# Storing a dense tensor-train matrix with the third output index outermost in every 512 columns

## The chip, the cores and the metric

The kernel runs on one core of a Trainium2 chip. The time is that of one execution on the device, in microseconds (us), as a median over runs. TensorE is PE in the profile, its weight loads PEld, VectorE DVE, ScalarE ACT, GpSimd POOL and SyncE SP.

## The reference

The input `x` is 8192 samples of 8 channels by 16 by 16, that is 2048 numbers each. Four residual layers follow one another; the change touches the first.

```
# layer 0: a tensor-train operator, cores [1,8,8,8], [8,16,16,8], [8,16,16,1] (rank, n_out, m_in, rank)
x = x + tt_matvec([core0, core1, core2], group_norm(x)) + bias
# layer 1: 3x3 convolution, batch norm over all samples, relu
x = x + relu(batch_norm(conv3x3(group_norm(x))))
# layer 2: two rounds of 7x7 Gaussian blurs of a mask and its square, then a threshold
x = x + (refine(group_norm(x)) > 0.5)
# layer 3: as layer 1
x = x + relu(batch_norm(conv3x3(group_norm(x))))
```

The three cores of layer 0 multiply out to one dense 2048 x 2048 matrix: entry (m0 m1 m2, n0 n1 n2) is the sum over the two ranks of core0[n0, m0] core1[n1, m1] core2[n2, m2]. The m indices are those of the input, the n indices those of the output, and n2 is the fastest in the order of the output's 2048 features.

## The kernel before

The 8192 samples are 64 tiles of 128. Everything is unrolled or looped by hand in each engine's own program, with semaphores between engines; there is no scheduler. The program has these stages, and a barrier of all engines stands between them:

1. The identity and the convolution's matrix are built.
2. `build_tt_matrix` multiplies the cores out into the dense matrix, once. It is kept in SBUF as a high and a low fp16 half, `w_hi` and `w_lo` (trace names `tt_hi` and `tt_lo`), of 16 blocks (k = m0 and the upper bit of m1) by 2048 output features.
3. `pass_1` takes the 64 tiles through layer 0 and the convolution of layer 1.
4. Batch norm factors; `pass_2` (relu, the blurs in fp32, the convolution of layer 3); batch norm factors; `pass_3`.

**Stage 2.** Cores 0 and 1 are first contracted to `a` (`a_hi`, `a_lo`: for each partition 8 channels m0 by 128 columns (n0 n1)), and core 2 is spread on a diagonal to `d` (`d_hi`, `d_lo`). Then 64 steps follow. In a step TensorE fills one PSUM bank of 512 fp32 columns with high x high + low x high + high x low; ScalarE rounds the bank into `w_hi` (line 194 of before); VectorE subtracts that from the bank and writes the rest into `w_lo` (line 218). There are 8 banks in a ring: TensorE may refill a bank when VectorE has finished with it (`lo_done`), ScalarE waits for `w_bank`, and VectorE for `hi_done`. A step of before is one n2 and one half q of the channels m0, and `place` gives where it goes:

```
v = w.rearrange("p (m g) (n k) -> p m g n k", g=2, k=W)
return v[:, 4 * q:4 * q + 4, mh, :, n2]
```

so that successive elements of the bank land 16 fp16 elements, 32 bytes, apart.

**Pass 1, tile by tile.** The 2048 output features are 4 groups (n of `tt`) of 512. `tt(t, n)` accumulates 16 blocks x 3 products, 48 matmuls with 512 columns of `w_hi` or `w_lo` as moving data, into one of two banks `tt_ps[n % 2]` (trace name `p_tt`, line 519). `residual(t, g)` on VectorE scales the bank, adds the tile and the bias and writes `x1` (line 602), then takes the statistics of the group. `tt(t, n)` waits until `residual(t, n - 2)` has freed its bank. TensorE's program for a slot is: tt 1 to 3 of tile t, transposes of tile t+1's normalised input, the convolution of tile t-1 (line 540), tt 0 of tile t+1, transposes of tile t.

Of the kernel before, what the change touches and what calls it, by code (L numbers as in the profile page):

```python
# [24 lines left out]
ALU = mybir.AluOpType  # L25
# [3 lines left out]
C, H, W = 8, 16, 16  # L29
HW = H * W  # L30
FEAT = C * HW
CH = C * H
GROUPS = 4
GF = FEAT // GROUPS
# [5 lines left out]
TT_SCALE = 64.0  # L40
TT_PART_SCALE = 64.0
# [9 lines left out]
class Tile:  # L51
# [14 lines left out]
    def place(self, ring):  # L66
        return self.base % ring


def need(engine, semaphore, value):  # L70

    if not isinstance(value, int) or value > 0:
        engine.wait_ge(semaphore, value)
# [41 lines left out]
def build_tt_matrix(nc, core0, core1, core2, diag, w_hi, w_lo):  # L115

    half = H // 2
    with ExitStack() as ctx:
        def sb(name, shape, dt=F32):
            return ctx.enter_context(nc.sbuf_tensor(name, shape, dt))

        def sem(name):
            return ctx.enter_context(nc.semaphore(name))

        c0 = sb("tt_c0", [RANK, C, C])
        c1 = sb("tt_c1", [RANK, H, H, RANK])  # L130
        c2 = sb("tt_c2", [P, W, W])
        c2_hi, c2_lo = sb("tt_c2_hi", [P, W, W], F16), sb("tt_c2_lo", [P, W, W], F16)
        dg = sb("tt_diag", [P, 2, half])
        a_hi, a_lo = sb("tt_a_hi", [P, C, C, H], F16), sb("tt_a_lo", [P, C, C, H], F16)
        d_hi = sb("tt_d_hi", [P, 2, W, half, W], F16)
        d_lo = sb("tt_d_lo", [P, 2, W, half, W], F16)
        ps = [ctx.enter_context(nc.psum_tensor(f"tt_ps{i}", [P, BANK], F32)) for i in range(8)]
        cores_in, diag_in = sem("tt_cores_in"), sem("tt_diag_in")
        a_banks = sem("tt_a_banks")
        a_hi_done, a_done = sem("tt_a_hi_done"), sem("tt_a_done")  # L140
        c2_hi_done, c2_lo_done = sem("tt_c2_hi_done"), sem("tt_c2_lo_done")
        d_done = sem("tt_d_done")
        w_bank = sem("tt_w_bank")
        hi_done, lo_done = sem("tt_hi_done"), sem("tt_lo_done")
        block = ctx.enter_context(nc.Block())
        steps = [(mh, n2, q) for mh in range(2) for n2 in range(W) for q in range(2)]

        def a_bank(g):

            return ps[g][:].rearrange("p (a m n) -> p m n a", a=8, m=C)  # L150

        def place(w, mh, n2, q):

            v = w.rearrange("p (m g) (n k) -> p m g n k", g=2, k=W)
            return v[:, 4 * q:4 * q + 4, mh, :, n2]

        @block.sync
        def _(sp):
            sp.dma_start(c0[:], core0).then_inc(cores_in, 16)
            sp.dma_start(c1[:], core1).then_inc(cores_in, 16)  # L160
            for m1 in range(H):
                sp.dma_start(c2[RANK * m1:RANK * m1 + RANK], core2[:, :, :, 0]).then_inc(diag_in, 16)
            sp.dma_start(dg[:].rearrange("p a b -> p (a b)"), diag).then_inc(diag_in, 16)

        @block.tensor
        def _(pe):
            pe.wait_ge(cores_in, 32)
            for n1 in range(H):

                last = nc.tensor.matmul(ps[n1 // 8][:, 64 * (n1 % 8):64 * (n1 % 8) + 64],  # L170
                                        c1[:, n1].rearrange("r m s -> r (m s)"),
                                        c0[:].rearrange("r m n -> r (m n)"), start=True, stop=True)
                if n1 % 8 == 7:
                    last.then_inc(a_banks, 1)
            pe.wait_ge(a_done, 2)
            for i, (mh, n2, q) in enumerate(steps):
                if n2 == 0 and q == 0:
                    pe.wait_ge(d_done, 2 * mh + 2)
                if i >= 8:
                    pe.wait_ge(lo_done, i - 7)  # L180
                for v, (a, d) in enumerate(((a_hi, d_hi), (a_lo, d_hi), (a_hi, d_lo))):
                    last = nc.tensor.matmul(ps[i % 8][:], d[:, mh, n2].rearrange("p a b -> p (a b)"),
                                            a[:, 4 * q:4 * q + 4].rearrange("p m a b -> p (m a b)"),
                                            start=(v == 0), stop=(v == 2))
                last.then_inc(w_bank, 1)

        @block.scalar
        def _(act):
            for g in range(2):
                act.wait_ge(a_banks, g + 1)  # L190
                nc.scalar.activation(a_hi[:, :, :, 8 * g:8 * g + 8], a_bank(g), ACT.Copy, scale=TT_PART_SCALE).then_inc(a_hi_done, 1)
            for i, (mh, n2, q) in enumerate(steps):
                act.wait_ge(w_bank, i + 1)
                nc.scalar.activation(place(w_hi, mh, n2, q), ps[i % 8][:].rearrange("p (m n) -> p m n", m=4),
                                     ACT.Copy, scale=TT_SCALE / TT_PART_SCALE ** 2).then_inc(hi_done, 1)

        @block.vector
        def _(dve):
            def spread(d, c2, mh):

                return dve.tensor_tensor(d[:, mh], c2[:].unsqueeze(2).broadcast_to([P, W, half, W]),
                                         dg[:, mh].unsqueeze(1).unsqueeze(3).broadcast_to([P, W, half, W]), ALU.mult)

            dve.wait_ge(diag_in, 16 * (H + 1))
            dve.tensor_scalar(c2_hi[:], c2[:], TT_PART_SCALE, None, ALU.mult).then_inc(c2_hi_done, 1)
            dve.wait_ge(c2_hi_done, 1)
            dve.scalar_tensor_tensor(c2_lo[:], c2[:], TT_PART_SCALE, c2_hi[:], ALU.mult, ALU.subtract).then_inc(c2_lo_done, 1)
            for g in range(2):
                dve.wait_ge(a_hi_done, g + 1)
                dve.scalar_tensor_tensor(a_lo[:, :, :, 8 * g:8 * g + 8], a_bank(g), TT_PART_SCALE,  # L210
                                         a_hi[:, :, :, 8 * g:8 * g + 8], ALU.mult, ALU.subtract).then_inc(a_done, 1)
            dve.wait_ge(c2_lo_done, 1)
            for mh in range(2):
                spread(d_hi, c2_hi, mh).then_inc(d_done, 1)
                spread(d_lo, c2_lo, mh).then_inc(d_done, 1)
            for i, (mh, n2, q) in enumerate(steps):
                dve.wait_ge(hi_done, i + 1)
                dve.scalar_tensor_tensor(place(w_lo, mh, n2, q), ps[i % 8][:].rearrange("p (m n) -> p m n", m=4),
                                         TT_SCALE / TT_PART_SCALE ** 2, place(w_hi, mh, n2, q), ALU.mult, ALU.subtract).then_inc(lo_done, 1)


def build_conv_matrix(nc, layer, lin_w, shift, c_hi, c_lo):
# [153 lines left out]
def pass_1(nc, tiles, x, tt_bias, w_hi, w_lo, c_hi, c_lo, ident, x1_out_d, y1_out_d, stats_d):  # L376


    with ExitStack() as ctx:
        def sb(name, shape, dt=F32):  # L380
            return ctx.enter_context(nc.sbuf_tensor(name, shape, dt))
# [4 lines left out]
        xs = sb("p1_x", [P, 2, FEAT])  # L386
        xhat = sb("p1_xhat", [P, FEAT])
        x1 = sb("p1_x1", [P, FEAT])
# [18 lines left out]
        tt_ps = [ctx.enter_context(nc.psum_tensor(f"p1_tt{i}", [P, BANK], F32)) for i in range(2)]  # L407
# [31 lines left out]
        def group(ap, g):  # L439
            return ap[:, GF * g:GF * g + GF]  # L440
# [137 lines left out]
        def _(dve):  # L578
# [17 lines left out]
            def residual(t, g):  # L596

                if g == 0:
                    dve.wait_ge(x_biased, t.times(1, 1))
                    need(dve, x1_stored, t.times(16))  # L600
                dve.wait_ge(tt_done, t.times(4, g + 1))
                dve.scalar_tensor_tensor(group(x1[:], g), tt_ps[g % 2][:], 1.0 / TT_SCALE, group(xs[:, t.place(2)], g),  # L602
                                         ALU.mult, ALU.add).then_inc(x1_done, 1)
                dve.wait_ge(x1_done, t.times(4, g + 1))
                dve.bn_stats(x1_st[:, g, :], group(x1[:], g))
                dve.drain()
                dve.bn_aggr(x1_mv[:, g, :], x1_st[:, g, :]).then_inc(x1_moments, 1)  # L607
# [14 lines left out]
            def slot(t):  # L622
# [3 lines left out]
                if cur:  # L626
                    residual(t, 1)
                if nxt:
                    norm_x(t + 1)
                if cur:  # L630
                    residual(t, 2)
                    norm_x1(t, 1)
                    residual(t, 3)
                    norm_x1(t, 2)
# [673 lines left out]
```

## Time and profile before

| | us |
|---|---|
| median of 3 runs | 6724.09 (6722.78 to 6724.12) |
| profiled execution, its own time | 6721.14 |
| its span, first to last instruction | 6719.3 |
| PE busy | 5994.8 (89%) |
| PEld busy | 3250.1 (48%) |
| DVE busy | 3701.8 (55%) |
| ACT busy | 2731.7 (41%) |
| POOL busy | 1417.2 (21%) |

Busy times are sums over stages with different limits. Line numbers are those of the kernel before. A timeline row is start, length, engine, line, operation, output, inputs, shapes and count; the length of a row is the recorded length of the instruction, and where instructions overlap in an engine's pipeline, the distance of two starts (here: the pitch) is shorter than it. In a group of rows, a line's busy time is followed by the mean length of one in ns and by the idle time of its engine ahead of it with what ended it. A row of the windows view is the window, its length, the busy time and (x count) of PE, PEld, DVE, ACT and POOL, the granted TensorE clock as a share of 2.4 GHz, the DMA share and GB/s.

### The profile page before, as it was taken

To read this page: it belongs to the slowest core of one execution; us is meant where nothing else is said; L and a number is where in the kernel's file an instruction comes from. 1 tells how busy PE (TensorE), PEld (TensorE's weight loads), DVE (VectorE), ACT (ScalarE), POOL (GpSimd) and SP (SyncE) were. 2 spreads that over 40 slices of the span, in tenths; PEclk is the share of its full clock that TensorE was granted. 3 is DMA by queue.
4 is the path that set the end of the run, shared out by engine and by line. 5 is a ranking of instruction groups with operands and counts; after the bars stand their busy time and mean duration, and the time that the engine had idled before them with its cause. 6 is when DMAs were issued, how large, how long until landed. Compare 5 with 4: busy or idle time off the path is not lost. (4 is left out here: it accounts for less than half of the span.)

```text
span 6719.3 us, 86528 instructions
## 1 busy us (share of the span) xinstructions
PE 5994.8 (89%) x30184; PEld 3250.1 (48%) x30184; DVE 3701.8 (55%) x6989; ACT 2731.7 (41%) x4163; POOL 1417.2 (21%) x1615
## 2 busy tenths in 40 slices
PE   5899999999999999999995999999999999998000
PEld 1455555555555555555552555555555555554000
DVE  8333333334333333333333888888888888886333
ACT  8111111111111111111113777777777777774677
POOL 0211111111111111111111333333333333331000
PEclk6999999999999999999997999999999999999555
DMA  0111111111111111111112323232323232321899
GB/s 2 51 69 65 58 58 58 57 73 61 58 58 57 60 73 58 58 57 58 64 64 95 106 103 114 101 113 103 112 101 113 103 111 101 113 99 70 366 425 408
DMA packets 117742, 683.92 MB, mean 102 GB/s; under 512 B 30728, under 2 KB 35080, under 8 KB 35336
## 3 DMA queue, kind: packets, MB, share of 16 engines
q1 hardware_dynamic: 117392, 679.48, 27.1%
q8 instruction: 192, 3.15, 0.2%
q14 instruction: 158, 1.29, 0.1%
HBM read 340.74 MB, written 338.69 MB: 101 GB/s over the span
## 5 line engine op out<-in xcount | busy, mean ns | idle before, releaser
L519 PE MATMUL p_tt<-tt_hi,p_xT_hi 128*128 128x512 f16 x4096 | 1552.5, 379 | 21.2 <-issue 20.0
L519 PE MATMUL p_tt<-tt_lo,p_xT_hi 128*128 128x512 f16 x4096 | 1552.4, 379 | 0.0
L519 PE MATMUL p_tt<-tt_hi,p_xT_lo 128*128 128x512 f16 x4096 | 1552.4, 379 | 0.0
L602 DVE SCALAR_TENSOR_TENSOR p_x<-p_tt,p_x 128x512 f32<-128x512 f32 x256 | 177.1, 692 | 1746.4 <-PE p_tt L519 1746.4
L846 PE MATMUL p_f<-p_mask,p_blur 128*128 128x512 f32 x2048 | 966.3, 594 | 1.0 <-ACT p_fsq L940 1.0
L852 PE MATMUL p_q<-p_sq,p_blur 128*128 128x512 f32 x2048 | 962.4, 592 | 1.6 <-ACT p_sq L956 1.6
L560 ACT ACTIVATE p_xT_hi<-p_tr 128x512 f16<-128x512 f32 x256 | 132.6, 602 | 1992.1 <-PE p_tr L509 1992.1
L519 PEld LDWEIGHTS p_tt<-tt_hi,p_xT_hi 128*128 128x128 f16 x4096 | 400.9, 98 | 493.0 <-issue 24.0
L519 PEld LDWEIGHTS p_tt<-tt_hi,p_xT_lo 128*128 128x128 f16 x4096 | 400.8, 98 | 483.2
L519 PEld LDWEIGHTS p_tt<-tt_lo,p_xT_hi 128*128 128x128 f16 x4096 | 400.8, 98 | 469.7
L852 PEld LDWEIGHTS p_q<-p_sq,p_blur 128*128 128x128 f32 x2048 | 389.0, 190 | 491.8 <-issue 472.6
L808 POOL TENSOR_TENSOR p_mask<-p_mask,p_step 128x512 f32<-128x512 f32 x256 | 326.9, 1278 | 1350.5 <-DVE p_step L1072 1348.8
L481 POOL TENSOR_TENSOR p_x_var<-p_x_mv,p_eps 128x1 f32<-128x1 f32 x256 | 76.5, 299 | 2453.1 <-DVE p_x_mv L607 2453.1
L846 PEld LDWEIGHTS p_f<-p_mask,p_blur 128*128 128x128 f32 x2048 | 374.5, 190 | 400.2 <-issue 398.4
L1072 DVE SCALAR_TENSOR_TENSOR p_step<-p_weight,p_step 128x512 f32<-128x512 f32 x512 | 340.1, 685 | 178.1 <-ACT p_weight L947 177.8
L940 ACT ACTIVATE p_fsq<-p_f 128x512 f32<-128x512 f32 x512 | 304.5, 595 | 308.4 <-PE p_f L846 291.0
L1194 ACT ACTIVATE p_relu<-p_y,offset,factor 128x256 f32<-128x256 f32 x512 | 370.2, 807 | 143.7 <-DMA p_y<-y_rows 143.7
L967 ACT ACTIVATE p_relu<-p_y,offset,factor 128x256 f32<-128x256 f32 x512 | 391.5, 828 | 60.5 <-DMA p_y<-y_rows 55.6
L572 ACT ACTIVATE p_x1T_hi<-p_tr 128x512 f16<-128x512 f32 x256 | 132.2, 602 | 644.3 <-PE p_tr L509 644.3
L540 PE MATMUL p_cv<-conv_lo,p_x1T_hi 128*128 128x256 f16 (+2 forms) x1408 | 380.7, 277 | 0.0
L540 PE MATMUL p_cv<-conv_hi,p_x1T_hi 128*128 128x256 f16 (+2 forms) x1408 | 370.8, 277 | 2.3 <-DVE p_x1T_lo L619 2.3
L540 PE MATMUL p_cv<-conv_hi,p_x1T_lo 128*128 128x256 f16 (+2 forms) x1408 | 370.8, 277 | 0.0
(123 smaller groups left out, 9204.4 us busy)
## 6 DMA issues: line engine op xcount, KB each, us to landing
x_rows<-p_x SPq DMA_DIRECT2D x128, 1024.0 KB, 5.3
y_rows<-p_y SPq DMA_DIRECT2D x128, 1024.0 KB, 3.9
p_y<-y_rows SPq DMA_DIRECT2D x128, 1024.0 KB, 7.0
p_x<-x_rows SPq DMA_DIRECT2D x128, 1024.0 KB, 7.3
p_x<-in_x_dram SPq DMA_DIRECT2D x64, 1024.0 KB, 6.8
out_dram<-p_relu SPq DMA_DIRECT2D x64, 1024.0 KB, 9.1
y_stats<-p_y_st SPq DMA_DIRECT2D x128, 24.0 KB, 1.5
p_bias<-in_L_conv_bias_dram SPq DMA_DIRECT2D x1, 1024.0 KB, 4.6
```

What stands on the lines that cost most here:

```text
L519: last = nc.tensor.matmul(tt_ps[n % 2][:], a[:, k, :], group(b[:, k, :], n), start=(k == 0 and i == 0), stop=(k == BLOCKS - 1 and i == 2))
L540: last = nc.tensor.matmul(cv_ps[n % 2][:, o:o + P * (j1 - j0)], a[:, w_in, :], b[:, P * j0:P * j1], start=(i == 0 and v == 0), stop=(i == ...
L560: act.activation(xT_hi[:, 4 * j:4 * j + 4, :], tr_ps[j][:].rearrange("p (k b) -> p k b", k=4), ACT.Copy).then_inc(tr0_hi, 1)
L572: act.activation(x1T_hi[:, 4 * j:4 * j + 4, :], tr_ps[j][:].rearrange("p (k b) -> p k b", k=4), ACT.Copy).then_inc(tr1_hi, 1)
L602: dve.scalar_tensor_tensor(group(x1[:], g), tt_ps[g % 2][:], 1.0 / TT_SCALE, group(xs[:, t.place(2)], g), ALU.mult, ALU.add).then_inc(x1_d ...
L808: pool.tensor_tensor(m, m, step[:, u, :], ALU.add).then_inc(mask_done, 1)
L846: last = nc.tensor.matmul(f_ps[o][:], blur[:, h, P * o:P * o + P], flat(part(mask, t.place(2), cg, h)), start=(h == 0), stop=(h == 1))
L852: last = nc.tensor.matmul(q_ps[o][:], blur[:, h, P * o:P * o + P], flat(part(sq, it, cg, h)), start=(h == 0), stop=(h == 1))
L940: act.activation(fsq[:, u % 4, :], f_ps[o][:], ACT.Square).then_inc(fsq_done, 1)
L967: return act.activation(relu[:, HW * c:HW * c + HW].rearrange("b (h w) -> b h w", w=W), ys[:, t.place(2), :, H * c:H * c + H].rearrange("b ...
L1072: dve.scalar_tensor_tensor(step[:, u, :], weight[:, u % 4, :], 1.0, step[:, u, :], ALU.min, ALU.mult).then_inc(step_done, 1)
L1194: last = act.activation(relu[:, t.place(4), HW * c:HW * c + HW].rearrange("b (h w) -> b h w", w=W), ys[:, t.place(4), :, H * c:H * c + H]. ...
```

## The change

Inside each group of 512 output columns, the matrix's columns are put in another order: third output index n2 outermost, then the 32 pairs (n0 n1) of the group. A step of the build becomes two successive n2 (`pair`) for one column group g and all 8 channels m0. There are still 64 steps, of one bank of 512 columns. `place` now takes 64 neighbouring columns of 8 blocks. TensorE fills a bank with two sets of three matmuls of 256 columns each in place of three of 512; their moving data and their place in the bank are 8 runs of 32 elements. In pass 1 `residual` undoes the order as it reads the bank: successive elements come from PSUM addresses 32 fp32 apart, 16 of them in a row. The matmuls of pass 1, their operands' shapes, the semaphores and the order of all other work are as before.

```diff
--- before.py
+++ after.py
@@ -143,16 +143,21 @@
         w_bank = sem("tt_w_bank")
         hi_done, lo_done = sem("tt_hi_done"), sem("tt_lo_done")
         block = ctx.enter_context(nc.Block())
-        steps = [(mh, n2, q) for mh in range(2) for n2 in range(W) for q in range(2)]
+        cols = CH // GROUPS
+        steps = [(mh, pair, g) for mh in range(2) for pair in range(W // 2) for g in range(GROUPS)]
 
         def a_bank(g):
 
             return ps[g][:].rearrange("p (a m n) -> p m n a", a=8, m=C)
 
-        def place(w, mh, n2, q):
-
-            v = w.rearrange("p (m g) (n k) -> p m g n k", g=2, k=W)
-            return v[:, 4 * q:4 * q + 4, mh, :, n2]
+        def place(w, mh, pair, g):
+
+            v = w.rearrange("p (m h) f -> p m h f", h=2)
+            at = GF * g + 2 * cols * pair
+            return v[:, :, mh, at:at + 2 * cols]
+
+        def bank(i):
+            return ps[i % 8][:].rearrange("p (m r) -> p m r", m=C)
 
         @block.sync
         def _(sp):
@@ -173,15 +178,17 @@
                 if n1 % 8 == 7:
                     last.then_inc(a_banks, 1)
             pe.wait_ge(a_done, 2)
-            for i, (mh, n2, q) in enumerate(steps):
-                if n2 == 0 and q == 0:
+            for i, (mh, pair, g) in enumerate(steps):
+                if pair == 0 and g == 0:
                     pe.wait_ge(d_done, 2 * mh + 2)
                 if i >= 8:
                     pe.wait_ge(lo_done, i - 7)
-                for v, (a, d) in enumerate(((a_hi, d_hi), (a_lo, d_hi), (a_hi, d_lo))):
-                    last = nc.tensor.matmul(ps[i % 8][:], d[:, mh, n2].rearrange("p a b -> p (a b)"),
-                                            a[:, 4 * q:4 * q + 4].rearrange("p m a b -> p (m a b)"),
-                                            start=(v == 0), stop=(v == 2))
+                for n in range(2):
+                    for v, (a, d) in enumerate(((a_hi, d_hi), (a_lo, d_hi), (a_hi, d_lo))):
+                        last = nc.tensor.matmul(bank(i)[:, :, cols * n:cols * n + cols],
+                                                d[:, mh, 2 * pair + n].rearrange("p a b -> p (a b)"),
+                                                a[:].rearrange("p m a b -> p m (a b)")[:, :, cols * g:cols * g + cols],
+                                                start=(n == 0 and v == 0), stop=(n == 1 and v == 2), skip_group_check=True)
                 last.then_inc(w_bank, 1)
 
         @block.scalar
@@ -189,9 +196,9 @@
             for g in range(2):
                 act.wait_ge(a_banks, g + 1)
                 nc.scalar.activation(a_hi[:, :, :, 8 * g:8 * g + 8], a_bank(g), ACT.Copy, scale=TT_PART_SCALE).then_inc(a_hi_done, 1)
-            for i, (mh, n2, q) in enumerate(steps):
+            for i, (mh, pair, g) in enumerate(steps):
                 act.wait_ge(w_bank, i + 1)
-                nc.scalar.activation(place(w_hi, mh, n2, q), ps[i % 8][:].rearrange("p (m n) -> p m n", m=4),
+                nc.scalar.activation(place(w_hi, mh, pair, g), bank(i),
                                      ACT.Copy, scale=TT_SCALE / TT_PART_SCALE ** 2).then_inc(hi_done, 1)
 
         @block.vector
@@ -213,10 +220,10 @@
             for mh in range(2):
                 spread(d_hi, c2_hi, mh).then_inc(d_done, 1)
                 spread(d_lo, c2_lo, mh).then_inc(d_done, 1)
-            for i, (mh, n2, q) in enumerate(steps):
+            for i, (mh, pair, g) in enumerate(steps):
                 dve.wait_ge(hi_done, i + 1)
-                dve.scalar_tensor_tensor(place(w_lo, mh, n2, q), ps[i % 8][:].rearrange("p (m n) -> p m n", m=4),
-                                         TT_SCALE / TT_PART_SCALE ** 2, place(w_hi, mh, n2, q), ALU.mult, ALU.subtract).then_inc(lo_done, 1)
+                dve.scalar_tensor_tensor(place(w_lo, mh, pair, g), bank(i),
+                                         TT_SCALE / TT_PART_SCALE ** 2, place(w_hi, mh, pair, g), ALU.mult, ALU.subtract).then_inc(lo_done, 1)
 
 
 def build_conv_matrix(nc, layer, lin_w, shift, c_hi, c_lo):
@@ -599,7 +606,9 @@
                     dve.wait_ge(x_biased, t.times(1, 1))
                     need(dve, x1_stored, t.times(16))
                 dve.wait_ge(tt_done, t.times(4, g + 1))
-                dve.scalar_tensor_tensor(group(x1[:], g), tt_ps[g % 2][:], 1.0 / TT_SCALE, group(xs[:, t.place(2)], g),
+                dve.scalar_tensor_tensor(group(x1[:], g).rearrange("p (n k) -> p n k", k=W),
+                                         tt_ps[g % 2][:].rearrange("p (k n) -> p n k", k=W), 1.0 / TT_SCALE,
+                                         group(xs[:, t.place(2)], g).rearrange("p (n k) -> p n k", k=W),
                                          ALU.mult, ALU.add).then_inc(x1_done, 1)
                 dve.wait_ge(x1_done, t.times(4, g + 1))
                 dve.bn_stats(x1_st[:, g, :], group(x1[:], g))
```

On TensorE, at the start of stage 2's 64 steps (each row is one matmul, with the bank it writes and what it waits for): before,

```order
L182 MATMUL tt_ps0<-tt_a_hi,tt_d_hi 128x512 [waits tt_d_done,tt_a_done]
L182 MATMUL tt_ps0<-tt_a_lo,tt_d_hi 128x512
L182 MATMUL tt_ps0<-tt_a_hi,tt_d_lo 128x512
L182 MATMUL tt_ps1<-tt_a_hi,tt_d_hi 128x512
L182 MATMUL tt_ps1<-tt_a_lo,tt_d_hi 128x512
L182 MATMUL tt_ps1<-tt_a_hi,tt_d_lo 128x512
```

and in the changed kernel,

```order
L188 MATMUL tt_ps0<-tt_a_hi,tt_d_hi 128x8x32 [waits tt_d_done,tt_a_done]
L188 MATMUL tt_ps0<-tt_a_lo,tt_d_hi 128x8x32
L188 MATMUL tt_ps0<-tt_a_hi,tt_d_lo 128x8x32
L188 MATMUL tt_ps0<-tt_a_hi,tt_d_hi 128x8x32
L188 MATMUL tt_ps0<-tt_a_lo,tt_d_hi 128x8x32
L188 MATMUL tt_ps0<-tt_a_hi,tt_d_lo 128x8x32
L188 MATMUL tt_ps1<-tt_a_hi,tt_d_hi 128x8x32
```

Bank 0 takes six matmuls of 8 x 32 columns where it took three of 512, and bank 1 follows.

On ScalarE, the whole of stage 2 up to the barrier behind it (the last row), before with -, changed with +:

```order
-L191 ACT_TABLE_LOAD
-L191 ACTIVATE tt_a_hi<-tt_ps 128x64x8 x2
-L194 ACTIVATE tt_hi<-tt_ps 128x4x128 x64
+L198 ACT_TABLE_LOAD
+L198 ACTIVATE tt_a_hi<-tt_ps 128x64x8 x2
+L201 ACTIVATE tt_hi<-tt_ps 128x8x64 x64
 L122 UNCONDITIONAL_BRANCH
```

The order stays; each of the 64 writes goes from 4 x 128 single elements to 8 runs of 64. VectorE's 64 rows of line 218 (225) change in the same way.

## Rows read from the trace of the kernel before

**Rows 1.** Busy time by window, from the windows view.

```profile
29.00:33.00 4.00, 3.98 (x10) 1.50 (x11) 4.00 (x2) 2.50 (x2) 0.00 (x0) 1.00 0.00 0
60.00:100.00 40.00, 26.65 (x56) 5.24 (x55) 40.00 (x19) 40.00 (x20) 0.00 (x0) 0.50 0.00 0
...
200.00:3575.00 3375.00, 3351.52 (x18497) 1794.65 (x18495) 1283.14 (x2792) 414.54 (x763) 585.95 (x701) 1.00 0.16 60
```

**Rows 2.** Groups of instructions by line and shape, from 0 to 170 us.

```profile
L194 ACT ACTIVATE tt_hi<-tt_ps 128x512 f16<-128x512 f32 x64 | 139.4, 2902 | 6.7 <-PE tt_ps L182 6.7
L218 DVE SCALAR_TENSOR_TENSOR tt_lo<-tt_ps,tt_hi 128x512 f16<-128x512 f32 x63 | 137.3, 2630 | 0.0
...
L182 PE MATMUL tt_ps<-tt_a_hi,tt_d_hi 128*128 128x512 f16 x64 | 37.4, 584 | 46.3 <-DVE tt_lo L218 40.4 <-DVE tt_d_lo L201 5.9
```

**Rows 3.** Timeline where the 64 steps begin.

```profile
29.02 0.59 PE L182 MATMUL tt_ps<-tt_a_hi,tt_d_hi 128*128 128x512 f16 x1 [5.91 <-DVE tt_d_lo L201]
...
30.50 4.57 ACT L194 ACTIVATE tt_hi<-tt_ps 128x512 f16<-128x512 f32 x2 [6.75 <-PE tt_ps L182]
...
32.38 7.04 ACT L194 ACTIVATE tt_hi<-tt_ps 128x512 f16<-128x512 f32 x3
...
33.12 0.38 PE L182 MATMUL tt_ps<-tt_a_lo,tt_d_hi 128*128 128x512 f16 x1
...
33.20 2.39 DVE L218 SCALAR_TENSOR_TENSOR tt_lo<-tt_ps,tt_hi 128x512 f16<-128x512 f32 x1
```

**Rows 4.** Timeline from the last steps to pass 1's first transposes and evictions.

```profile
167.94 4.67 DVE L218 SCALAR_TENSOR_TENSOR tt_lo<-tt_ps,tt_hi 128x512 f16<-128x512 f32 x2
...
172.88 0.35 SPq L444 DMA_DIRECT2D p_bias<-in_L_conv_bias_dram  x1
...
186.45 3.67 PE L509 MATMUL p_tr<-ident,p_xhat 128*128 128x128 f32 x16 [29.44 <-DVE p_xhat L592]
...
187.60 0.60 ACT L560 ACTIVATE p_xT_hi<-p_tr 128x512 f16<-128x512 f32 x1 [17.68 <-PE p_tr L509]
188.23 0.69 DVE L619 TENSOR_TENSOR p_xT_lo<-p_tr,p_xT_hi 128x512 f16<-128x512 f32 x1 [1.84 <-ACT p_xT_hi L560]
```

**Rows 5.** Timeline of the evictions of `a`, bank 1, and what follows.

```profile
23.16 0.60 ACT L191 ACTIVATE tt_a_hi<-tt_ps 128x512 f16<-128x512 f32 x1 [2.82 <-PE tt_ps L170]
23.79 0.69 DVE L210 SCALAR_TENSOR_TENSOR tt_a_lo<-tt_ps,tt_a_hi 128x512 f16<-128x512 f32 x1 [1.92 <-ACT tt_a_hi L191]
24.39 2.28 DVE L201 TENSOR_TENSOR tt_d_hi<-tt_c_hi,tt_diag 128x2048 f16<-128x2048 f16 x1
```

**Rows 6.** Timeline pieces: back-to-back evictions in pass 1 (ACT), pass 2 (DVE).

```profile
1037.84 2.06 ACT L572 ACTIVATE p_x1T_hi<-p_tr 128x512 f16<-128x512 f32 x4 [10.21 <-PE p_tr L509]
...
5001.39 0.68 DVE L1062 SCALAR_TENSOR_TENSOR p_step<-p_f,p_mask 128x512 f32<-128x512 f32 x1
5001.99 0.68 DVE L1065 SCALAR_TENSOR_TENSOR p_var<-p_q,p_fsq 128x512 f32<-128x512 f32 x1
```

**Rows 7.** Timeline of PE: first row of a convolution's 66 matmuls; first behind them.

```profile
279.44 0.27 PE L540 MATMUL p_cv<-conv_hi,p_x1T_hi 128*128 128x256 f16 x1
...
286.96 0.38 PE L519 MATMUL p_tt<-tt_hi,p_xT_hi 128*128 128x512 f16 x1
```

**Rows 8.** Windows around pass 1's last matmul (columns as in Rows 1).

```profile
3575.00:3576.00 1.00, 0.39 (x4) 0.10 (x2) 0.00 (x0) 0.57 (x1) 0.00 (x0) 1.00 0.00 0
...
3580.00:3582.00 2.00, 0.00 (x0) 0.00 (x0) 0.00 (x0) 0.00 (x0) 0.25 (x2) 0.50 0.00 0
```

**Rows 9.** Pass 1: group of line 602, two timeline rows, PE's waits 200-3560 us.

```profile
L602 DVE SCALAR_TENSOR_TENSOR p_x<-p_tt,p_x 128x512 f32<-128x512 f32 x256 | 177.1, 692 | 1746.4 <-PE p_tt L519 1746.4
...
1019.78 2.48 DVE L619 TENSOR_TENSOR p_xT_lo<-p_tr,p_xT_hi 128x512 f16<-128x512 f32 x4
...
1026.83 0.38 PE L519 MATMUL p_tt<-tt_hi,p_xT_hi 128*128 128x512 f16 x1
...
PE p_tt L519 <- DVE p_xT_lo L619: 1.1, 1, 1.1
```

## Prediction, made before the changed kernel had run

> **What bounds the kernel now.** I read the windows view first, then the groups of the first 170 us, then the timeline at the edges of stage 2, and last pass 1's waits. The windows show two different regimes. From 200 to 3575 us TensorE is busy for 3351.5 of 3375 us at the full clock, with VectorE at 1283 us: pass 1 belongs to TensorE. From 60 to 100 us VectorE and ScalarE are both busy all the time, and TensorE runs at half of its clock [rows 1]. That is stage 2. It spends about 143 us on only 64 banks, from the first matmul at 29.02 us [rows 3] to VectorE's last write, which ends at 167.94 + 4.67 = 172.61 us [rows 4]. The two write groups explain it: 2902 ns recorded for a write on ScalarE, 2630 ns on VectorE, and TensorE idle for 40.4 us ahead of the first matmuls of the steps, because VectorE's write has not freed the bank [rows 2]. The recorded lengths overlap. The pitch is the better number: VectorE starts its first write at 33.20 us and ends the 64th at 172.61, so 139.4/64 = 2.18 us each. Everything after is a chain with no slack: the barrier, the loads of bias and x at 172.88, statistics, and transposes at 186.45 us, 13.84 us behind the end of stage 2 [rows 4]. So each microsecond taken from stage 2 comes off the whole time.
>
> **What a write costs, and why.** ScalarE's first write starts at 30.50, its second at 32.38 us, and VectorE's first write only begins at 33.20 [rows 3]. So ScalarE alone already takes 1.88 us a bank: neither the other engine nor a wait makes this slow. What is special in it is the address pattern, single fp16 elements 32 bytes apart. The nearest row with another pattern is the eviction of `a`: the same operations and sizes, fp32 from PSUM to fp16 in SBUF, but in runs of 8 elements (16 bytes), and it takes 0.60 us on ScalarE and 0.69 us on VectorE [rows 5]. The new writes have runs of 64 elements, longer still. I price them as these rows. Back to back, four evictions of ScalarE take 2.06 us, a pitch of (2.06 - 0.60)/3 = 0.49 us, and two three-operand instructions of VectorE that read PSUM start 0.60 us apart [rows 6].
>
> **The change part by part.**
>
> *Writes (64 on each engine).* From a pitch of 2.18 us to 0.49 (ScalarE) and 0.60 (VectorE). If instructions did not overlap across the semaphores between the engines, VectorE would need 0.69 us, its recorded length.
>
> *TensorE in stage 2.* It goes from 192 matmuls of 512 columns to 384 of 256. The columns are the same. The convolution of pass 1 has such matmuls: 66 of them with 17,664 columns go from 279.44 to 286.96 us, 7.52 us or 0.426 ns a column, so 0.109 us for 256 columns, weight loads hidden [rows 7]. A step is 6 x 0.109 = 0.654 us. That is just above VectorE's 0.60: with fast writes TensorE becomes the bound of stage 2, and by little. No row shows a matmul whose moving data or output has runs of 32. Its cost lies between nothing and, by the only stride penalty that the trace shows, some 3 to 4 times (2.18 against 0.60). I take nothing, because 32 elements in a run are nearer to the 8-element runs that cost nothing.
>
> *The clock.* TensorE starts stage 2 at half clock: ten matmuls are done between 29.02 and 33.12 us [rows 1, 3]. The same columns will take the same time after the change, so by 33.12 us 3.33 steps are done in both. In before the waits for VectorE then bring the clock down, to 0.50 in the window from 60 us [rows 1]. In the changed kernel TensorE has work all the time, as in pass 1, where it keeps 1.00, so I take full clock for the rest. VectorE starts at 33.20 us as now and has 3 banks waiting for it, hence it doesn't hold TensorE: with 8 banks, step 8 begins near 36.2 us and needs the bank that VectorE frees at about 33.9.
>
> *The end of stage 2.* TensorE: 33.12 + 60.67 x 0.654 = 72.80 us, and the last matmul's results some 0.2 us later. Then one write on each engine; in pass 1 the same pair takes 188.23 + 0.69 - 187.60 = 1.32 us from ScalarE's start to VectorE's end [rows 4]. Stage 2 ends at 74.3 us, against 172.61: **98.3 us less**. With VectorE at 0.69 us it would be bound by VectorE, 33.2 + 64 x 0.69 = 77.4 us, and 95.2 us less.
>
> *Start of pass 1.* The transposes at 186.45 take 3.67 us, at half clock. After pass 1 the clock is 1.00 at 3575 us, when TensorE stops, and 0.50 from 3580 [rows 8]. The new pause between stage 2 and the transposes is 74.3 + 13.8 - 73.0, about 15 us, much longer than those 5. So the transposes stay at half clock, and nothing is won; if not, they take about half, 1.8 us less.
>
> *The residual in pass 1 (256 instructions).* It reads PSUM with a stride of 32 fp32. Line 210 already reads PSUM with a stride of 64 fp32 between successive elements, and takes 0.69 us [rows 5], the same as the contiguous 692 ns of line 602 [rows 9]. I take nothing. The bound above is again the strided write's 2.18 us, 1.5 us more each. The cover for it is large: VectorE sits idle 1746 us ahead of line 602, 6.8 us each. What is late next is line 619, whose first bank is ready at 1019.78 + 0.69 = 1020.5 us, while TensorE comes to it at 1026.83 [rows 9]; the residual can grow by over 6 us before TensorE waits. Only on the last tile is 1.5 us bare.
>
> The Trainium skill has a rule that speaks against this part: in "Advanced Engine Details and Errata", section "PSUM Cachelines", a PSUM line is 8 bytes (two fp32), any non-contiguous pattern there slows matmuls significantly, and every two successive elements should be neighbours. The matmuls' new outputs, 32 neighbours in a run, keep that rule and lose nothing by it. The residual's reads break it, each element on a line of its own, but for VectorE the trace disagrees, with 0.69 us at a stride of 64. By the rule carried over to VectorE the sum would still be the same but for the last tile.
>
> **Sum.** 98.3 us off the profiled execution's 6721.14 gives 6622.8. The median of before stands 2.95 us above that execution, so I predict 6724.09 - 98.3 = **6625.8 us**. What can be told from no change is about 0.2%, 13.4 us.
>
> **Rivals.**
>
> *TensorE's steps take twice as long (7%).* Either the runs of 32 halve the rate of matmuls, or short waits keep the clock at half. For it: TensorE would be the bound of stage 2, so all of it counts, the patterns are in no row, and the clock did fall in this very loop [rows 1]. Against: the clock fell there while TensorE had work a third of the time. Price: 33.12 + 60.67 x 1.31 = 112.6, end at 114.1 us, 58.5 us less, 6665.6 us.
>
> *One engine's step lies between, 0.70 to 0.97 us (9%).* The two writers and TensorE share PSUM and SBUF more tightly than in any row. In before, ScalarE's pitch went from 1.88 alone to 2.18 with VectorE beside it, 15% more. Up to 0.97 us: 33.12 + 60.67 x 0.97 + 1.5 = 93.5 us, 79 us less, 6645 us.
>
> *The writes stay slow (2%).* If it were not the 32-byte stride but the distance of blocks or the number of rows, nothing would change: 6724 us. Rows 5 speak against it.
>
> *Slower (3%).* The residual's scattered PSUM reads disturb TensorE's writes into the other bank. Line 210 ran while TensorE was hardly working, so no row excludes it. Each of 256 residuals would have to cost TensorE 98.3/256 = 0.38 us for no gain at all, and 0.44 us of its 0.69 for 0.2% slower. Contiguous reads cost it nothing visible: TensorE waits in pass 1 for VectorE's results 1.1 us in all [rows 9]. At 0.5 us each it would be 128 - 98.3 = 30 us slower, 6754 us.
>
> *The forecast (79%).* Stage 2 shortens by 95 to 98.3 us, with up to 1.8 us more from the clock and 1.3 us of spread of the runs: 6622 to 6631.
>
> **How the numbers follow.** The forecast's own range holds 79%. Taking in the case between gives 88% and reaches 6645; I put the range at 6620 to 6645. It leaves the doubled step, the writes that stay slow and the slower case outside. Faster by over 0.2%: 79 + 9 + 7 = 95%; within 0.2%: 2%; slower: 3%.
>
> **What the changed profile would show.** The writes to `w_hi` and `w_lo` at about 0.60 and 0.69 us each. VectorE's last of them at about 74 us. PEclk 1.00 from 34 to 73 us, and TensorE without idle time there, with VectorE waiting a little for ScalarE's results. Line 602's successor at 692 ns, and 3375 us for pass 1 as now. The prediction is wrong if the new matmuls start more than 0.109 us apart, if the new writes last much over 0.7 us, or if pass 1's tiles grow.

## The result, and the profile after

The changed kernel takes **6626.41 us** (median of 4 runs, 6623.96 to 6628.21) against 6724.10 for the kernel before, measured beside it. The ratio is 0.9854, that is 1.5% less time, with a 95% interval of 0.9842 to 0.9866. The prediction was 6625.8 us, with a range of 6620 to 6645. The profiled execution of the changed kernel took 6626.84 us (6721.14 before).

The page of the changed kernel, its first block: busy time, share of the span, instructions.

```profile
span 6625.1 us, 86912 instructions
PE 5951.9 (90%) x30376; PEld 3270.2 (49%) x30376; DVE 3602.7 (54%) x6989; ACT 2630.3 (40%) x4163; POOL 1417.0 (21%) x1615
```

VectorE and ScalarE lost 99 and 101 us of busy time each. The groups of the first 95 us of the changed kernel answer to [rows 2]; its line 201 is line 194 of before, 225 is 218, 188 is 182:

```profile
L225 DVE SCALAR_TENSOR_TENSOR tt_lo<-tt_ps,tt_hi 128x512 f16<-128x512 f32 x64 | 40.5, 687 | 0.0
L201 ACT ACTIVATE tt_hi<-tt_ps 128x512 f16<-128x512 f32 x64 | 38.3, 598 | 11.0 <-PE tt_ps L188 7.4
L188 PE MATMUL tt_ps<-tt_a_hi,tt_d_hi 128*128 128x256 f16 x128 | 35.5, 277 | 5.9 <-DVE tt_d_lo L208 5.9
```

A write fell from 2902 to 598 ns on ScalarE and from 2630 to 687 ns on VectorE, and the 40.4 us that TensorE waited for VectorE's writes are gone: what is left ahead of its first matmul is the wait for `d`. The windows view of the changed kernel (columns as in the table's note: PE, PEld, DVE, ACT, POOL, granted clock, DMA share, GB/s) answers to [rows 1]:

```profile
33.00:45.00 12.00, 12.00 (x112) 10.75 (x111) 12.00 (x22) 10.97 (x19) 0.00 (x0) 1.00 0.01 1
...
110.00:3480.00 3370.00, 3343.86 (x18461) 1791.04 (x18459) 1280.39 (x2787) 415.13 (x764) 583.92 (x697) 1.00 0.16 60
```

TensorE now works all the time through the new stage 2, at the full clock from 31.5 us on (before that its matmuls start at half the pace), and pass 1 looks as it did. The edges of stage 2 in the changed kernel's timeline answer to [rows 3, 4]:

```profile
28.83 0.37 PE L188 MATMUL tt_ps<-tt_a_hi,tt_d_hi 128*128 128x256 f16 x1 [5.90 <-DVE tt_d_lo L208]
...
31.51 0.27 PE L188 MATMUL tt_ps<-tt_a_lo,tt_d_hi 128*128 128x256 f16 x1
...
71.53 2.00 DVE L225 SCALAR_TENSOR_TENSOR tt_lo<-tt_ps,tt_hi 128x512 f16<-128x512 f32 x3
...
73.80 0.35 SPq L451 DMA_DIRECT2D p_bias<-in_L_conv_bias_dram  x1
...
87.47 3.67 PE L516 MATMUL p_tr<-ident,p_xhat 128*128 128x128 f32 x16 [15.30 <-DVE p_xhat L599]
...
90.94 0.63 PE L526 MATMUL p_tt<-tt_hi,p_xT_hi 128*128 128x512 f16 x1
```

Stage 2 ends at 71.53 + 2.00 = 73.53 us, where 74.3 was predicted, 99.1 us earlier than before. The transposes of pass 1 begin 99.0 us earlier (87.47 against 186.45) and still take 3.67 us, at half clock (0.50 in the window over them):

```profile
87.50:91.00 3.50, 3.50 (x17) 3.44 (x18) 1.42 (x3) 1.79 (x3) 3.50 (x1) 0.50 0.00 0
```

How much of the 99 us reaches the end can be followed at milestones of the two traces. The residual's instructions, in the views of one line (count, shortest/median/longest in ns, first and last start in us), before and then changed:

```profile
L602 DVE SCALAR_TENSOR_TENSOR p_x<-p_tt,p_x x256: 691/692/693, 200.6 to 3556.1; 128x512 f32<-128x512 f32 x128
```

```profile
L609 DVE SCALAR_TENSOR_TENSOR p_x<-p_tt,p_x x256: 691/692/693, 102.5 to 3457.9; 128x512 f32<-128x512 f32 x128
```

The first residual is 98.1 us earlier, so 0.9 us were given back at the start of pass 1: its first four matmuls, from 90.94 us on, take 0.63 us each in the changed kernel and the fifth 0.50, where before they take 0.42 (its timeline at 189.92) and then 0.38 us. The last residual is 98.2 us earlier, so the 64 tiles themselves kept their pace. The last store of the output, before and changed, in the same form:

```profile
L1181 SPq DMA_DIRECT2D out_dram<-p_relu x64: 332/355/366, 6250.6 to 6715.0; - x64
```

```profile
L1190 SPq DMA_DIRECT2D out_dram<-p_relu x64: 332/355/366, 6154.8 to 6620.7; - x64
```

The first store is 95.8 us earlier and the last 94.3. So 3.9 us more were lost behind pass 1 in this pair of executions, in stages that the change doesn't touch. The four runs of the changed kernel alone lie 4.2 us apart, and the medians differ by 97.7 us; I take these 3.9 us for the spread of single executions, and the traces of all ten kernels of this document bear it out: from the last residual to the last store, which is the same work in all of them, they take 3158.9 to 3163.4 us. The trace of before has the shortest, 3158.9, and the changed kernel's 3162.8 lies well inside.

### The profile page after: what moved, and what is told of

It is laid out like the page before. It is cut to its first block and busy times, and to the rows that moved or that the text cites. A ratio compares the mean times of both kernels' runs of the same rounds, so it can differ in the third digit from the quotient of the medians.

```text
span 6625.1 us, 86912 instructions
## 1 busy us (share of the span) xinstructions
PE 5951.9 (90%) x30376; PEld 3270.2 (49%) x30376; DVE 3602.7 (54%) x6989; ACT 2630.3 (40%) x4163; POOL 1417.0 (21%) x1615
```

## The experiments

Each was made on one core, beside runs of the kernel before on the same chip (medians of these: 6724.23 us for residual_only, run_sweep, stride_sweep and which_side, 6723.28 us for the other four). Pitches below are distances of starts in the timeline, from the fourth instruction of a quarter of stage 2 to its last, where no other stretch is named. Code cuts are marked by three dots. The versions that change the write patterns fill the matrix in other orders, and residual_only permutes the layer's output, so these compute something else and serve for timing alone.

**The residual's scattered read alone.** The kernel before, with one part of the change.

```diff
-                dve.scalar_tensor_tensor(group(x1[:], g), tt_ps[g % 2][:], 1.0 / TT_SCALE, group(xs[:, t.place(2)], g),
+                dve.scalar_tensor_tensor(group(x1[:], g).rearrange("p (n k) -> p n k", k=W),
+                                         tt_ps[g % 2][:].rearrange("p (k n) -> p n k", k=W), 1.0 / TT_SCALE,
+                                         group(xs[:, t.place(2)], g).rearrange("p (n k) -> p n k", k=W),
```

> The kernel before with one part of the change alone: the residual of pass 1 reads its PSUM bank with a stride of 32 fp32, as in the changed kernel, while the matrix keeps its old order (the layer's output features are therefore permuted inside each group of 512). Theory (a scattered PSUM read costs VectorE nothing, and nothing to TensorE): line 602 at 692 ns, pass 1 as before, 6724 us within 3 us. Rival (the reads cost VectorE like the scattered writes of stage 2, 2.2 us, or disturb TensorE's writes): line 602 over 1 us, hidden but for some 1.5 us at the last tile; or, if TensorE is disturbed, from 0.1 us each 26 us more or above.

Measured: 6725.04 us (10 runs, 6723.06 to 6726.02), ratio to before 1.0, interval 0.999 to 1.0009. Its line 602, and TensorE's wait for VectorE in pass 1 (total, times, longest):

```profile
L602 DVE SCALAR_TENSOR_TENSOR p_x<-p_tt,p_x x256: 690/692/693, 200.5 to 3556.9; 128x512 f32<-128x512 f32 x128
...
PE p_tt L519 <- DVE p_xT_lo L621: 1.1, 1, 1.1
```

The theory holds, the rival falls. A read of PSUM with a stride of 128 bytes costs VectorE nothing (692 ns as before), and it takes nothing from TensorE, which was writing the other bank meanwhile.

**How long a run must be.** The kernel before, with another pattern of the writes in each quarter of stage 2.

```diff
-        steps = [(mh, n2, q) for mh in range(2) for n2 in range(W) for q in range(2)]
+        steps = [(mh, n2, q) for mh in range(2) for q in range(2) for n2 in range(W)]
...
+        RUNS = (1, 2, 4, 8)
...
-            v = w.rearrange("p (m g) (n k) -> p m g n k", g=2, k=W)
-            return v[:, 4 * q:4 * q + 4, mh, :, n2]
+            Q = 2 * mh + q
+            v = w[:, 4 * Q:4 * Q + 4].rearrange("p k f -> p (k f)")
+            return v.rearrange("p (a n b) -> p n a b", b=RUNS[Q], n=W)[:, n2]
```

> The kernel before with its old matmuls, and the 64 writes in another pattern in each quarter of stage 2: runs of 1, 2, 4 and 8 neighbouring fp16 elements, the starts of two runs always 16 times the run apart (32, 64, 128 and 256 bytes); the matrix's entries are permuted, all are written. Theory (what costs is a single 2-byte element in its own piece of SBUF; a run as long as 16 bytes is free): a pitch of 2.18 us in the first quarter, about 1.1 in the second, 0.65 in the third and fourth (TensorE's three matmuls of 512), so stage 2 takes about 35 + 18 + 10 + 10 = 73 us in place of 139, and the kernel 6658 us. Rival (the reach of the pattern or the number of rows costs, not the length of a run): all four quarters stay at about 2.2 us, 6724 us.

Measured: 6650.83 us, one run (6658 expected). VectorE's pitch is 2.16 us a bank with runs of one, and 0.65 us with runs of 2, 4 and 8. Windows inside the first, third and fourth quarter:

```profile
39.00:65.00 26.00, 16.38 (x36) 3.29 (x36) 26.00 (x13) 26.00 (x14) 0.00 (x0) 0.56 0.00 1
...
78.00:87.00 9.00, 9.00 (x43) 4.10 (x42) 9.00 (x15) 8.34 (x14) 0.00 (x0) 1.00 0.00 1
89.00:98.00 9.00, 8.36 (x39) 3.59 (x37) 9.00 (x15) 8.34 (x14) 0.00 (x0) 1.00 0.01 2
```

The rival (reach or number of rows) falls: 256 rows of two elements, 64 bytes apart, are as fast as anything. My own number for runs of two, 1.1 us, was wrong as well: two neighbours are enough. Sixteen banks at 0.65 in place of 1.1 us make the 7 us that the run came out below the forecast. ScalarE, while banks are ready for it at the start of that quarter, even starts its writes of pairs 0.47 to 0.48 us apart.

**How far apart single elements may be.** The same frame, single elements at four strides.

```diff
+        STRIDES = (8, 4, 2, 1)
...
+            v = w.rearrange("p (m g) f -> p m g f", g=2)[:, 4 * q:4 * q + 4, mh]
+            s = STRIDES[2 * mh + q]
+            return v.rearrange("p m (h n s) -> p m h s n", s=s, n=CH)[:, :, n2 // s, n2 % s]
```

> As run_sweep, but single elements at a stride of 8, 4, 2 and 1 elements (16, 8, 4, 2 bytes) in the four quarters. Theory (elements that share 16 bytes are cheap): 2.18 us a bank at 16 bytes, between 0.65 and 1.1 at 8 bytes, 0.65 at 4 and 2 bytes: 35 + 14 + 10 + 10 = 69 us, the kernel 6654 us. Rival (any stride over one costs the same): 2.18 us in three quarters and 0.65 in the last, 115 us, the kernel 6700 us.

Measured: 6661.26 us, one run (6654 expected). VectorE's pitch is 2.27 us at 16 bytes, 1.14 at 8 bytes, 0.61 at 4 and 0.60 at 2. ScalarE's is 2.27 and 1.14 as well; at 4 bytes it is 0.57 to 0.59 while banks are ready for it and 0.65, TensorE's pace, behind that, and at 2 bytes it is TensorE's throughout. Windows inside the first two quarters:

```profile
37.00:67.00 30.00, 18.36 (x39) 3.62 (x39) 30.00 (x14) 30.00 (x15) 0.00 (x0) 0.54 0.00 1
72.00:86.00 14.00, 10.81 (x39) 3.02 (x38) 14.00 (x14) 14.00 (x14) 0.00 (x0) 0.94 0.00 1
```

The cost of a lone element grows with the stride up to 16 bytes, 1.14/512 = 2.2 ns at 8 bytes and 4.4 ns at 16, and hardly beyond: 32 bytes gave 2.14 to 2.20. "Any stride costs the same" falls, and my 0.65 to 1.1 us for 8 bytes was a little too low. On ScalarE the three strides of 4, 8 and 16 bytes stand as 0.57, 1.14 and 2.27 us: the time doubles with the stride, at about 4.4 ns for each 16 bytes that the pattern passes over. So at 4 bytes ScalarE still pays something against its 0.48 us for pairs, and VectorE, which takes 0.60 us for any of the fast patterns, hides it.

**Lone elements further apart, and pairs close together.**

`FORMS` gives, for each quarter, the elements in a run and the distance of two starts in elements.

```diff
+        FORMS = ((1, 32), (1, 32), (2, 8), (2, 16))
...
+            r, s = FORMS[2 * mh + q]
+            if not mh:
+                return w[:, 0:8].rearrange("p k f -> p (k f)").rearrange("p (a n) -> p n a", n=32)[:, 16 * q + n2]
+            v = w[:, 8 + 4 * q:12 + 4 * q].rearrange("p k f -> p (k f)")
+            lo = s // r
+            return v.rearrange("p (h a n b) -> p h n a b", h=16 // lo, n=lo, b=r)[:, n2 // lo, n2 % lo]
```

> The kernel before with its old matmuls; 32 writes of single elements 64 bytes apart, then 16 of pairs of neighbours whose starts are 16 bytes apart, then 16 of pairs 32 bytes apart (all entries are written, in another order). Theory (a lone 2-byte element that opens another 16 bytes costs over 4 ns; two neighbours go out as one and cost nothing extra): 2.15 to 2.3 us a bank in the first 32, 0.65 or below (TensorE's pace) in the others; stage 2 about 70 + 21 = 91 us, the kernel 6676 us. Rival (the distance decides, because successive accesses 16 or 32 bytes apart meet in one piece of the memory and those 64 bytes apart do not): 0.65 us in the first 32, and about 1.1 us for the pairs at 16 and 32 bytes: 21 + 35 = 56 us, 6641 us.

Measured: 6680.52 us, one run (6676 expected). Lone elements 64 bytes apart take 2.41 to 2.44 us a bank, a little more than the 2.15 to 2.3 expected. Pairs 16 bytes apart take VectorE 0.60 us (from 112.14 us on, while it works off a backlog), and pairs 32 bytes apart 0.65, TensorE's pace.

```profile
35.00:107.00 72.00, 42.75 (x96) 8.79 (x94) 72.00 (x31) 72.00 (x31) 0.00 (x0) 0.53 0.00 0
...
120.50:129.50 9.00, 8.84 (x41) 3.82 (x39) 9.00 (x16) 8.96 (x15) 0.00 (x0) 1.00 0.01 2
```

The rival, by which the distance decides and 64 bytes would be fast, falls. What is slow is a 2-byte element that is written without a neighbour, 8 bytes or more from the next. The distance alone does not decide: in pairs 16 bytes apart 512 elements pass over the same 4096 bytes as lone ones 8 bytes apart, and VectorE takes 0.60 us for them in place of 1.14.

**Which engine pays, and for reading or for writing.** High and low halves of the matrix scattered or contiguous on their own, by quarter. `NEAR` says for each quarter whether the high half and the low half are contiguous.

```diff
+        NEAR = ((False, False), (True, False), (False, True), (True, True))
...
+            if NEAR[2 * mh + q][low]:
+                return v[:, :, CH * n2:CH * n2 + CH]
+            return v.rearrange("p m (n k) -> p m n k", k=W)[:, :, :, n2]
...
-                dve.scalar_tensor_tensor(place(w_lo, mh, n2, q), ps[i % 8][:].rearrange("p (m n) -> p m n", m=4),
+                dve.scalar_tensor_tensor(place(w_lo, mh, n2, q, True), ps[i % 8][:].rearrange("p (m n) -> p m n", m=4),
```

> As run_sweep, with each half of the matrix either in the old scattered order (stride 32 bytes) or contiguous, quarter by quarter: both scattered; high contiguous and low scattered; high scattered and low contiguous; both contiguous. (High and low halves of an entry then lie in different places, so the products are not the reference's.) Theory (each engine pays for its own scattered writes, and reads cost nothing): ScalarE 1.9 to 2.2 us a bank in quarters 1 and 3 and 0.6 in 2 and 4; VectorE 2.2 in 1 and 2; in quarter 3 VectorE's own instruction, which reads scattered and writes in a row, takes 0.69 us and waits for ScalarE. Rival (VectorE pays for the scattered read, not the write): its instruction takes 2.2 us in quarter 3 and 0.69 us in quarter 2.

Measured: 6688.30 us, one run. Timeline rows of the second quarter (ScalarE writes in a row, VectorE scattered), then of the third (the reverse):

```profile
80.70 0.60 ACT L197 ACTIVATE tt_hi<-tt_ps 128x512 f16<-128x512 f32 x1 [1.55 <-PE tt_ps L185]
82.85 0.60 ACT L197 ACTIVATE tt_hi<-tt_ps 128x512 f16<-128x512 f32 x1 [1.56 <-PE tt_ps L185]
...
117.66 1.07 DVE L221 SCALAR_TENSOR_TENSOR tt_lo<-tt_ps,tt_hi 128x512 f16<-128x512 f32 x1 [1.08 <-ACT tt_hi L197]
119.82 1.06 DVE L221 SCALAR_TENSOR_TENSOR tt_lo<-tt_ps,tt_hi 128x512 f16<-128x512 f32 x1 [1.09 <-ACT tt_hi L197]
...
123.59 1.41 ACT L197 ACTIVATE tt_hi<-tt_ps 128x512 f16<-128x512 f32 x2
...
124.13 1.07 DVE L221 SCALAR_TENSOR_TENSOR tt_lo<-tt_ps,tt_hi 128x512 f16<-128x512 f32 x1 [1.08 <-ACT tt_hi L197]
```

In the second quarter ScalarE is done in 0.60 us and then waits, by way of TensorE, for VectorE, whose pitch is 2.15 us. In the third ScalarE's pitch is 2.14 us and VectorE waits for it. So each engine pays for its own scattered writes, as much when the other writes in a row as when both write scattered. To move only one of the halves would have won next to nothing. The rival was not wholly wrong: VectorE's instruction with a scattered read of `w_hi` takes 1.07 us, not the 0.69 I expected. A scattered read of SBUF costs too, about a quarter of what the write costs (0.38 us against 2.15 - 0.60 = 1.55); in pitches it is the same, 0.98 us against 0.60 while VectorE works off its backlog at the start of the third quarter. That ScalarE's scattered writes beside it make this instruction long is ruled out by the last row: the quarter's last one, at 124.13 us, still takes 1.07 us, though ScalarE has been writing in a row since 123.59 us.

**What bounds the new stage 2: more for TensorE, then less.** Both from the changed kernel; the first new line is that of four_products, the second that of two_products.

```diff
-                    for v, (a, d) in enumerate(((a_hi, d_hi), (a_lo, d_hi), (a_hi, d_lo))):
+                    for v, (a, d) in enumerate(((a_hi, d_hi), (a_lo, d_hi), (a_hi, d_lo), (a_lo, d_lo))):
...
+                    for v, (a, d) in enumerate(((a_hi, d_hi), (a_lo, d_hi))):
...
```

> The changed kernel with a fourth product (low x low) in each half step of stage 2: 8 matmuls of 256 columns a step in place of 6. Theory (TensorE bounds the new stage 2, with VectorE's 0.60 us a bank just under its 0.654): a step takes 8 x 0.109 = 0.872 us, stage 2 is 64 x 0.218 = 14 us longer, 6640 us, with the clock at full. Rival (VectorE bounds it, at 0.65 us a bank with its waits): 0.872 - 0.65 = 0.22 us of it show all the same, so the sum alone does not tell; what tells is VectorE's pitch in this and the next run: by the rival it stays at 0.65 in the next.

> The changed kernel without the third product (high x low) in stage 2: 4 matmuls of 256 columns a step. The matrix loses the low half of core 2, so the output is less exact. Theory: TensorE's step falls to 0.436 us, and VectorE's 0.60 us becomes the bound: it works from 33.0 us without a gap, 64 x 0.60 = 38.4, so stage 2 ends near 71.4 + 0.1 us in place of 73.5: 2 us less, not the 14 us that the matmuls lose; 6624 us. Rival 1 (VectorE was the bound before): no gain at all. Rival 2 (TensorE's waits for free banks bring its clock down, as in the kernel before): a step of 0.87 us, stage 2 ends some 13 us later, 6639 us.

Measured: four products 6639.51 us (4 runs, 6638.26 to 6639.98), ratio to before 0.9875, interval 0.986 to 0.989: 13.1 us above the changed kernel's median, or 13.9 as differences to each one's runs of before. Two products 6622.18 us (4 runs, 6619.72 to 6623.66), ratio 0.985, interval 0.9835 to 0.9865: 4.2 us, or 3.4, below it. Windows of two_products, and its last writes:

```profile
40.00:50.00 10.00, 9.93 (x69) 5.12 (x68) 10.00 (x18) 9.91 (x18) 0.00 (x0) 1.00 0.00 1
...
67.77 3.67 DVE L225 SCALAR_TENSOR_TENSOR tt_lo<-tt_ps,tt_hi 128x512 f16<-128x512 f32 x6
```

With two products VectorE's pitch is 0.598 us over all 64 banks, and stage 2 ends at 71.44 us, 2.1 us earlier (2 were expected; the median shows 1 to 2 us more, within the spread). With four it is 0.873, as expected (8 x 0.109 = 0.872). In the changed kernel itself it starts at 0.598, while VectorE works off its backlog, and is 0.655 from the 26th bank on. So TensorE bounds the new stage 2, its step 9% longer than VectorE's. The rival by which VectorE was the bound before falls, and so does the one by which the clock would go down.

**A version that beats both.** What stands bare behind stage 2 is the load of the first tiles. The changed kernel, with these loads moved ahead.

```diff
             sp.dma_start(dg[:].rearrange("p a b -> p (a b)"), diag).then_inc(diag_in, 16)
+            for out, source, done in early:    # bias, tile 0, tile 1, into buffers allocated around stage 2
+                sp.dma_start(out, source).then_inc(done, 16)
...
-            sp.dma_start(bias[:], tt_bias.broadcast_to([P, FEAT])).then_inc(bias_in, 16)
-            sp.dma_start(xs[:, 0], x[0]).then_inc(x_in[0], 16)
-            sp.dma_start(xs[:, 1], x[1]).then_inc(x_in[1], 16)
```

> The changed kernel, and beside it the three loads that open pass 1 (bias and the first two tiles, 1 MB each) are issued at the start of stage 2, into buffers that are kept from there on. Theory: they land while TensorE builds the matrix, so the 7.5 us that VectorE waits for them behind the barrier goes, and nothing else moves: 6619 us, 7.5 us below the changed kernel. Rival (the loads' writes into SBUF slow the writes and the moving data of stage 2): stage 2 grows by some us, and up to all of it is given back, 6626 us.

Measured: **6617.89 us** (5 runs, 6617.35 to 6618.63), ratio to before 0.9844, interval 0.983 to 0.9857, 8.5 us below the changed kernel's median (7.7 as differences to each one's runs of before). In its timeline:

```profile
33.99 0.27 PE L190 MATMUL tt_ps<-tt_a_lo,tt_d_hi 128*128 128x256 f16 x1
...
67.47 7.24 DVE L227 SCALAR_TENSOR_TENSOR tt_lo<-tt_ps,tt_hi 128x512 f16<-128x512 f32 x11
...
75.03 2.47 DVE L584 BATCH_NORM_STATS2 p_x_st<-p_x 128x6 f32<-128x512 f32 x4 [0.33 <-PEq L122]
...
81.44 3.67 PE L511 MATMUL p_tr<-ident,p_xhat 128*128 128x128 f32 x16 [8.09 <-DVE p_xhat L594]
```

The statistics begin right behind the barrier, and the transposes at 81.44 in place of 87.47 us: 6.0 us. Stage 2 ended 1.2 us later than in the changed kernel (74.71 against 73.53), so from its end to the transposes it is 6.7 us in place of 13.9: 7.2 of the 7.5 expected. The 1.2 us don't speak for the rival. Here the matmuls of stage 2 go to the full pace at 33.99 us and in the changed kernel's trace at 31.51, 12 matmuls of 256 columns later, which is 12 x (0.213 - 0.109) = 1.2 us; the pitch behind that is 0.655 us in both. The step comes as late in traces without early loads, at 34.20 us in two_products and 33.77 in four_products, so it is a matter of the single execution. The residual's group, in the form used above:

```profile
L604 DVE SCALAR_TENSOR_TENSOR p_x<-p_tt,p_x x256: 691/692/693, 95.7 to 3450.9; 128x512 f32<-128x512 f32 x128
```

The first residual is 6.8 us and the last 7.0 us earlier than in the changed kernel, which leaves 0.7 to 1.5 us of the difference of medians to the spread.

## Why the prediction was right

The sum was 98.3 us off, to 6625.8 us; measured were 97.7 off the median, 6626.41 us. That the two agree within 0.6 us is partly luck: single executions of one kernel lie some 4 us apart, the profiled pair alone differs by 94.3 us, and two errors of the sum of 0.8 and 0.9 us cancel (below). What the traces bear out is the mechanism, within about 1 us at the end of stage 2 and at the last residual. By its steps:

- **Stage 2 is bare, and VectorE's and ScalarE's writes set it.** Right: 99.1 us came off stage 2 and 98.2 of them were still there at the last residual.
- **The writes' new price.** Right: 0.60 us on ScalarE and 0.69 on VectorE were predicted; 598 and 687 ns are in the trace, with a pitch of 0.598 us where VectorE has a backlog. The row that carried it, the eviction of `a` [rows 5], was well chosen, but it was more than needed: runs of two would have done, and no row of before could show that.
- **The reason for the old price.** Right in kind: the sweeps show that it is the lone 2-byte element, 8 bytes or more from the next. The number of rows and the other engine's scattered writes do not matter, and the reach hardly does. One remark of mine falls: that ScalarE's pitch grew from 1.88 to 2.18 us because VectorE joined. In which_side ScalarE writes scattered at 2.14 us while VectorE writes in a row. The first pitch of a series is short on VectorE too, 1.99 us in before, where ScalarE was at work all along; what makes it short is not shown.
- **TensorE becomes the bound at 0.654 us a step.** Right: 0.655 in the trace. Matmuls whose moving data and output are 8 runs of 32 elements start 0.109 us apart, as contiguous ones do, which I had taken without a row.
- **The clock.** Right: 1.00 from 33 us to the end of the stage, 0.50 again in the transposes. One reference of the prediction doesn't carry what it is cited for: it puts TensorE at half clock from 29.02 to 33.12 us by [rows 1, 3], and the window from 29 to 33 us in [rows 1] prints 1.00. What shows the half is the distance of starts alone, 512 columns in 0.43 us there and in 0.22 us from 33.12 us on; why the printed clock differs is open. The rise came earlier than I assumed: at 31.51 us, where it was at 33.12 in the kernel before. That made stage 2 about 0.8 us shorter than the sum, together with a start 0.19 us earlier, and it was luck: in two_products, four_products and early_loads, whose stages 2 begin alike, the step lies at 33.8 to 34.2 us. The return in pass 1 came later, and took 0.9 us. The two cancel.
- **The residual costs nothing.** Right: 692 ns, and the part alone measured 1.0. The Trainium skill's "PSUM Cachelines" section in "Advanced Engine Details and Errata" would have each scattered element on a line of its own. For VectorE's reads with a stride of 128 bytes no penalty shows: 692 ns, as for contiguous ones.

The same page of the Trainium skill, in "SBUF Cachelines", says that lines are 16 bytes and that at least two hits on a line are needed to absorb the latency. The runs agree for pairs (0.60 us at 16 bytes) and for lone elements 16 bytes apart (2.27 us). They don't for lone elements 8 bytes apart, two on each line, which take 1.14 us and not 0.60, nor on ScalarE for lone elements 4 bytes apart, four on each line, with 0.57 us against 0.48. Which mechanism gives these numbers together is open: it would need a pattern of pairs with a gap inside one line, which wasn't run.

## What to carry to other kernels

When two engines write fp16 with a stride, look at the recorded length of the write against that of a contiguous one of the same size in the same trace. If it is several times longer, let the layout have at least two neighbouring elements in the innermost run of every write, and give the reordering to an operand that is read from PSUM, where in this kernel it was free. Then ask which engine is next: here TensorE's step was already 9% above VectorE's, so by these pitches a further gain in the writes would have brought nothing, and the loads behind the barrier were worth more (8.5 us).

## What the runs showed of the hardware

- Writes of 512 fp16 elements per partition from fp32 in PSUM, a bank each: on VectorE lone elements 4, 8, 16, 32 and 64 bytes apart take 0.61, 1.14, 2.27, 2.15 to 2.20, and 2.43 us a bank; pairs 16, 32 or 64 bytes apart take no more than 0.65 us. ScalarE is alike from 8 bytes on; below, its own pace is faster, 0.57 us for lone elements 4 bytes apart and 0.48 us for pairs 64 bytes apart.
- VectorE's read of fp16 elements 32 bytes apart from SBUF costs 0.38 us more for 512 of them (1.07 against 0.69 us), while its read of fp32 128 bytes apart in PSUM costs nothing.
- In two_products TensorE had short waits ahead of 47 of its weight loads (12.4 us in all from 33 us on, the longest 0.3 us) and its clock stayed at 1.00. In the kernel before, the waits were up to 1.8 us, and the clock was 1.00 to 38 us, 0.50 from 40 us on.
- The time at which TensorE's matmuls go from half to full pace in stage 2 differs between traces of kernels whose stage 2 begins alike, 31.5 us in one and 33.8 to 34.2 us in three others, and moves the end of a stage that TensorE bounds by over 1 us.
